# Six weight blocks for the first token half in the second feed-forward, two of them split into the stored-key tile

### What is the reference?

```python
x = x + tanh(g_xattn[1]) * mlstm(layernorm(x), ctx, ctx, Wi, bi, Wf, bf, ln_scale)   # second attention
x = x + tanh(g_ffn[1]) * ffn1(layernorm(x), gate_w, gate_proj, up_proj, down_proj)   # second feed-forward

def ffn1(x, ...):                 # 1024 tokens, 8 experts of 176 columns, top 2
    top_w, sel = top_k(x_flat @ gate_w.T, 2); top_w = softmax(top_w)
    tw = zeros((n, 8)).at[tok_ids, sel].add(top_w)
    g = einsum('nd,efd->enf', x_flat, gate_proj)
    u = einsum('nd,efd->enf', x_flat, up_proj)
    eo = einsum('enf,edf->end', silu(g) * u, down_proj)
    return einsum('end,ne->nd', eo, tw)
```

### What does the change do?

In the second feed-forward six blocks, not four, run for the first token half ahead of the second; the transposes and router products of batches 2 and 3 move from ahead of item 4 to ahead of item 6. Blocks 13 and 14 (its fifth and sixth) leave the ring: their two parts go into the tile of the stored keys, `kst`, in the part of batch 0 and of batch 1, once the second attention's scores of that batch are done. GpSimd splits blocks 12, 13 and 14 within the second attention, after batches 0, 1 and 2 of its loop; before, block 12 was split at the head of the feed-forward, and 13 and 14 inside it. The last attention's keys are then stored in the order 2, 3, 0, 1, and the sixteen steps in which VectorE quantises the context move three items later.

```diff
-EARLY, LATE = (4, 4, 4), 3
-SECOND = (4, 4, 4)
+EARLY, LATE = (4, 6, 4), 3
+SECOND = EARLY
+EXTRA = (13, 14,)
+RING = [w for w in range(WBLOCKS) if w not in EXTRA]
-ROUTING = ({8: (0, 8)}, {0: (0, 4), 4: (4, 4)}, {1: (0, 4), 5: (4, 4)})
+ROUTING = ({8: (0, 8)}, {0: (0, 4), 6: (4, 4)}, {1: (0, 4), 5: (4, 4)})
+K3_ORDER = (2, 3, 0, 1)
+        def weight_parts(w):
+            if w in EXTRA:
+                return [kst[:, EXTRA.index(w), n * BLK:(n + 1) * BLK] for n in range(2)]
+            return whi[:, RING.index(w) % WR, :], wlo[:, RING.index(w) % WR, :]
...
             def split_weights(w):
                 pool.wait_ge(*s_wraw[w % RR].at(w))
-                if w >= WR:
-                    old = w - WR
+                if w in EXTRA and w < FFN_FIRST[2]:
+                    pool.wait_ge(*s.pe_a.at(2, EXTRA.index(w), PAIRS - 1))
+                elif w not in EXTRA and RING.index(w) >= WR:
+                    old = RING[RING.index(w) - WR]
                     part = max(p for p in range(3) if FFN_FIRST[p] <= old)
                     pool.wait_ge(*s.pe_down.at(part, items[part].index((old - FFN_FIRST[part], 1))))
...
             def feed_forward(part):                      # GpSimd
-                if part < 2:
+                if part == 0:
                     split_weights(FFN_FIRST[part] + WR - 1)
...
                 if b:
                     head_rstd(b - 1)
+                if b < B - 1:
+                    split_weights(FFN_FIRST[1] + WR - 1 + b)
...
-                    if part == 1 and 2 <= i < 18:        # VectorE
-                        quantise_context(*divmod(i - 2, 4))
+                    if part == 1 and 5 <= i < 21:
+                        quantise_context(*divmod(i - 5, 4))
                     if part == 1 and i in K3_ITEMS:
-                        keys(3, K3_ITEMS.index(i), "k32")
+                        keys(3, K3_ORDER[K3_ITEMS.index(i)], "k32")
```

More of the change, by code:

```diff
@@ L212, in flamingo @@
         qx = qtmp[:].rearrange("p u (k s) -> p u k s", k=KC)
-        reps = whi[:, 1, :].rearrange("p (j m) -> p j m", j=4)
+        def weight_parts(w):
+            if w in EXTRA:
+                return [kst[:, EXTRA.index(w), n * BLK:(n + 1) * BLK] for n in range(2)]
+            return whi[:, RING.index(w) % WR, :], wlo[:, RING.index(w) % WR, :]
+        reps = weight_parts(25)[0].rearrange("p (j m) -> p j m", j=4)
         def split3(b):
@@ L384, in _ @@
                     sp.dma_start(b3[:], b3_in).then_inc(*s_b3.tick(1))
-                    for b in (0, 1):
-                        load_keys(k3_in, b, b, 4, 32)
+                    for b in K3_ORDER[0:2]:
+                        load_keys(k3_in, b, b % 2, 4, 32)
                 if w == 18:
-                    for b in (2, 3):
-                        sp.wait_ge(*s.k_st.at(3, b - 2))
+                    for b in K3_ORDER[2:4]:
+                        sp.wait_ge(*s.k_st.at(3, b + 2))
                         load_keys(k3_in, b, b % 2, 4, 32)
@@ L613, in hidden @@
                     w = FFN_FIRST[part] + f
+                    high_, low_ = weight_parts(w)
                     if hh == 0:
@@ L622, in hidden @@
                         for k in range(KC):
-                            for wt, xt in ((whi, xTh), (wlo, xTh), (whi, xTl)):
-                                mm = pe.matmul(ps[:, bank, :], wt[:, w % WR, col + k * P:col + (k + 1) * P],
+                            for wt, xt in ((high_, xTh), (low_, xTh), (high_, xTl)):
+                                mm = pe.matmul(ps[:, bank, :], wt[:, col + k * P:col + (k + 1) * P],
                                                xt[:, k, hh * HALF:(hh + 1) * HALF], start=n == 0, stop=n == 5)
@@ L655, in down @@
                         n = 0
-                        for ht, wt in ((hhi, whi), (hlo, whi), (hhi, wlo)):
+                        for ht, wt in ((hhi, high_), (hlo, high_), (hhi, low_)):
                             mm = pe.matmul(ps[:, t // 2, (t % 2) * C:(t % 2 + 1) * C],
-                                           ht[:, i % 3, tt * P:(tt + 1) * P], wt[:, w % WR, 4 * P:BLK],
+                                           ht[:, i % 3, tt * P:(tt + 1) * P], wt[:, 4 * P:BLK],
                                            start=f == 0 and n == 0 and t % 2 == 0,
@@ L1031, in keys @@
                 act.wait_ge(*s_kraw[b % 2].at(b, l == 3))
-                if l == 3 and b == 0:
+                if l == 3 and b == K3_ORDER[0]:
                     act.wait_ge(*s.pe_a.at(2, B - 1, PAIRS - 1))
@@ L1205, in feed_forward @@
                     if part == 1 and i in K3_ITEMS:
-                        keys(3, K3_ITEMS.index(i), "k31")
+                        keys(3, K3_ORDER[K3_ITEMS.index(i)], "k31")
                 if part == 2:
@@ L1442, in split_weights @@
                 pool.wait_ge(*s_wraw[w % RR].at(w))
-                if w >= WR:
-                    old = w - WR
+                if w in EXTRA and w < FFN_FIRST[2]:
+                    pool.wait_ge(*s.pe_a.at(2, EXTRA.index(w), PAIRS - 1))
+                elif w not in EXTRA and RING.index(w) >= WR:
+                    old = RING[RING.index(w) - WR]
                     part = max(p for p in range(3) if FFN_FIRST[p] <= old)
                     pool.wait_ge(*s.pe_down.at(part, items[part].index((old - FFN_FIRST[part], 1))))
-                rounded(whi[:, w % WR, :], raww[:, w % RR, :], s.w_hi.tick(w))
+                high_, low_ = weight_parts(w)
+                rounded(high_, raww[:, w % RR, :], s.w_hi.tick(w))
                 pool.wait_ge(*s.w_hi.at(w))
-                nc.gpsimd.tensor_tensor(wlo[:, w % WR, :], raww[:, w % RR, :], whi[:, w % WR, :].bitcast(F32),
+                nc.gpsimd.tensor_tensor(low_, raww[:, w % RR, :], high_.bitcast(F32),
                                         ALU.subtract).then_inc(*s.w_lo.tick(w))
@@ L1468, in feed_forward @@
                 n = 2 * FFN_BLOCKS[part]
-                if part < 2:
+                if part == 0:
                     split_weights(FFN_FIRST[part] + WR - 1)
-                else:
+                if part == 2:
                     round_tokens(2)
@@ L1475, in feed_forward @@
                     if 2 <= i < n - 1 and items[part][i - 2][1] == 1:
-                        w = FFN_FIRST[part] + items[part][i - 2][0] + WR
-                        if w < WBLOCKS:
-                            split_weights(w)
+                        old = FFN_FIRST[part] + items[part][i - 2][0]
+                        if old not in EXTRA and RING.index(old) + WR < len(RING):
+                            split_weights(RING[RING.index(old) + WR])
                     if part == 1 and i == n - 1:
```

### What did one profiled run look like?

The page is one execution under the profiler, slowest core; times in us unless marked ns, Lnnn a source line. Parts: engine busy times, 40 slices in busy tenths (PEclk is TensorE's granted clock), DMA queues, the critical chain, the costliest instruction groups (busy, mean ns, idle before and its releaser), DMA issues.

```text
span 652.2 us, 11681 instructions
## 1 busy us (share of the span) xinstructions
PE 558.6 (86%) x4353; PEld 429.7 (66%) x4381; DVE 452.5 (69%) x920; ACT 248.2 (38%) x446; POOL 312.4 (48%) x315
## 2 busy tenths in 40 slices
PE   2899999998988888789878999966978998769995
PEld 2666667787874466566557878833647787658773
DVE  2667765367352757877965798787786887767776
ACT  3366554222221455453212333321423454446440
POOL 3475403356539313566453975466361763531321
PEclk9999999899998899998798999998898999999999
DMA  8970000002100000000060262000000100000001
GB/s 237 272 171 28 25 3 2 24 25 73 50 1 22 27 1 1 3 2 7 18 138 0 79 140 83 24 25 24 2 24 1 49 2 1 0 1 3 1 19 50
DMA packets 9336, 27.00 MB, mean 41 GB/s; under 512 B 1984, under 2 KB 2880, under 8 KB 8000
## 3 DMA queue, kind: packets, MB, share of 16 engines
q1 hardware_dynamic: 9280, 26.25, 14.9%
HBM read 25.19 MB, written 1.05 MB: 40 GB/s over the span
## 4 chain that ended last, share of the span: by engine, by line
PE 56%; DVE 27%; POOL 6%; ACT 5%; issue 4%; DMA 0%; DVEq 0%; POOLq 0%; ACTq 0%
PE ps L624 17%; PE ps L657 9%; PE ps L419 3%; DVE stats L1616 2%; PE ps L488 2%; POOL xn L1377 2%; PE ps L454 2%; PE ps L518 2%; PE ps L582 1%; PE ps L432 1%; PE ps L563 1%; POOL rstd L1361 1%; PE ps L901 1%; PE ps L918 1%; PE ps L760 1%
## 5 line engine op out<-in xcount | busy, mean ns | idle before, releaser
L624 PE MATMUL ps<-arena,whi 128*128 128x512 f32 x464 | 164.5, 416 | 8.5 <-DVE tmpf L1902 4.4
L1486 POOL TENSOR_TENSOR arena<-tmpf,arena 128x512 fp32r<-128x512 f32 x58 | 77.5, 1337 | 128.3 <-ACT arena L1026 125.4
L1026 ACT ACTIVATE tmpf<-ps 128x512 f32<-128x512 f32 (+1 forms) x122 | 79.5, 652 | 145.9 <-PE ps L624 101.5
L624 PEld LDWEIGHTS ps<-arena,whi 128*128 128x128 f32 x464 | 91.9, 198 | 28.1 <-issue 4.6
L657 PE MATMUL ps<-whi,arena 128*128 128x256 f32 x464 | 91.5, 295 | 10.8 <-POOL arena L1486 8.6
L624 PE MATMUL ps<-arena,wlo 128*128 128x512 f32 x232 | 94.1, 406 | 0.0
L657 PEld LDWEIGHTS ps<-whi,arena 128*128 128x128 f32 x464 | 76.3, 193 | 13.7 <-POOL arena L1486 11.0
L1361 POOL TENSOR_TENSOR rstd<-ve,half 128x2 f32<-128x2 f32 x32 | 23.2, 724 | 111.1 <-DVE ve L1625 107.3
L657 PE MATMUL ps<-wlo,arena 128*128 128x256 f32 x232 | 65.9, 284 | 0.0
L1902 DVE SCALAR_TENSOR_TENSOR tmpf<-tmpf,ps 128x512 f32<-128x512 f32 x42 | 28.8, 686 | 49.4 <-ACT tmpf L1026 37.0
L1449 POOL TENSOR_TENSOR wlo<-raww,whi 128x768 fp32r<-128x768 f32 x29 | 56.8, 1958 | 2.4
(11 more groups left out here) (261 smaller groups left out, 1150.1 us busy)
## 6 DMA issues: line engine op xcount, KB each, us to landing
raww<-in_wff SPq DMA_DIRECT2D x29, 384.0 KB, 3.0
rawk<-in_k SPq DMA_DIRECT2D x32, 128.0 KB, 4.5
rawk<-in_k SPq DMA_DIRECT2D x16, 256.0 KB, 5.2
x<-in_x SPq DMA_DIRECT2D x4, 256.0 KB, 5.7
ctx<-in_ctx SPq DMA_DIRECT2D x1, 1024.0 KB, 7.2
ctxT<-in_ctxT SPq DMA_DIRECT2D x1, 1024.0 KB, 8.6
out<-x SPq DMA_DIRECT2D x4, 256.0 KB, 2.5
cb<-in_cb SPq DMA_DIRECT2D x1, 640.0 KB, 8.2
```

Source lines behind the costliest of these rows:

```text
L624: mm = pe.matmul(ps[:, bank, :], wt[:, w % WR, col + k * P:col + (k + 1) * P], xt[:, k, hh * HALF:(hh + 1) * HALF], start=n == 0, stop=n == 5)
L1026: return nc.scalar.activation(out_, in_, func, **kw).then_inc(*tick)
L1486: nc.gpsimd.tensor_tensor(hlo[:, i % 3, :], tmpf[:, 2 + i % 2, :], hhi[:, i % 3, :].bitcast(F32), ALU.subtract).then_inc(*s.h_lo.tick(part ...
```

### How long did it take before?

| what | before |
|---|---|
| median of 3 runs | 650.04 us (649.11 to 656.25) |
| the profiled execution | 653.97 us, its span 652.2 us |
| mean granted TensorE clock | 0.968 of full |
| PE busy | 558.6 us (86%) |
| DVE busy | 452.5 us (69%) |
| POOL busy | 312.4 us (48%) |
| ACT busy | 248.2 us (38%) |
| chain that ended last | PE 56%, DVE 27%, POOL 6%, ACT 5%, issue 4% |

### What happened to the run time?

Run time went down by 0.67%.

| | before | with the change |
|---|---|---|
| median, first measurement | 652.52 us (13 runs) | 647.82 us (13 runs) |
| median, second measurement | 654.16 us (23 runs) | 648.32 us (12 runs) |
| ratio, first | | 0.9933, 95% interval 0.9906 to 0.9960 |
| ratio, second | | 0.9931, 95% interval 0.9896 to 0.9966 |
| profiled executions | span 652.2 us, clock 0.968 | spans 652.2 us (clock 0.956) and 646.4 us (clock 0.968) |

The change makes the kernel 0.7% faster: 0.0067 x 650.04 = 4.4 us, interval 2.6 to 6.1 us.

What follows compares the result with a forecast made beforehand. The second feed-forward's start was taken as bound by one chain from VectorE's routing to TensorE's batch 3 transposes, then by TensorE. Sum: 2.1 + 1.1 - 0.5 = 2.7 us faster, so 647.3 us, range 644 to 650.5.

Steps and rivals of the forecast that it cites:

- The idle 2.11 us ahead of the transposes goes: Start of second feed-forward: two more first-half items, about 8.4 us of TensorE work, cover batch 3's token wait; 2.1 us gained.
- The wait for the second routing: Second feed-forward: stays, with the same router products and routing and one item's gate and up products covering it, two items later.
- Moving block 12's split out of the first routing frees 1.1 us: Head of second feed-forward: a small VectorE operation beside the split took 1.30 us, against 0.23 in the second routing.
- The splits in the attention cost 0.5 us and no new wait on TensorE: Second attention: about 3 us of splitting in each of three batches may stretch VectorE operations; 0.5 us allowed, no new wait.
- The context's quantisation has room, three items later: Second feed-forward: VectorE's quantisation of the context fits three items later; no term in the sum.
- The slower case of the prediction: Splits delay attention 1.3 to 3 us in each of two batches; keys and quantisation crowd VectorE late in feed-forward: about 652 us.

### Why was the prediction nearly right, and which step failed?

The forecast was 647.3 us, 2.7 less than before; 0.9933 x 650.04 is 645.7 us, 4.4 less, within the range. The main cause was forecast: two more items of the first token half ahead of the transposes of batch 3 hide the wait for its normalised tokens. It accounts for about half of the gain. With the change but block 12's split where it was, the stretch from the last head power (GpSimd's power in the head statistics of the last batch) to the second half's token weights took 30.50 us, against 23.76 + 8.82 = 32.58 before: 2.08 us. With the old order and all else of the change the kernel took 1.0003 of the time before (0.9971 to 1.0036), against 0.9933 and 0.9931 with the new order.

1. The idle 2.11 us ahead of the transposes goes: held. The wait is gone in the changed kernel, and the stretch is 2.08 us shorter; that the two agree to 0.03 us is in part luck, as 0.26 us of it lie ahead of the items that fill the wait.
2. The wait for the second routing (VectorE's choice of two experts for each token of the second half) stays: held. TensorE idled 2.32 us for it before and 2.28 in the changed kernel's second profile, with a low clock behind it both times (0.66 in the 5 us behind the wait). In the first profile the clock had fallen ahead of it; the idle time was 0.71 us and the clock behind it at full.
3. Moving block 12's split out of the first routing frees 1.1 us: the mechanism held, the size was 1.5 us (routing 7.52 us before, 6.02 with only that split moved, 7.51 with only that split moved back). One stretched operation was counted; one shortly before it had been stretched as well, 0.93 us for 0.43. In the changed kernel's second profile the stretch up to the last head power was 1.2 us shorter. The Trainium skill, "SBUF — State Buffer", section "Who interferes with whom", says that a VectorE instruction with two inputs in SBUF contends with a GpSimd instruction that reads SBUF, for a port pair that is held for a whole instruction, and that a reduction on this chip does not. This trace agrees: the two-input operations ended within 0.3 us behind GpSimd's, and the reduction beside the split kept its 0.42 us.
4. The splits in the attention cost 0.5 us and no new wait on TensorE: held where the clock stayed at full. From the first to the third head power of the attention's batches it took 40.02 us before, and 40.49 to 40.51 in three of the six profiles with the splits of blocks 13 and 14 in it. The other three show 42.23 to 42.26, 2.2 us more than before, as the clock fell behind the first power; in the changed kernel's first profile that was at 266 us, ahead of the split of block 13. In neither profile without these two splits did it fall at that place. Whether they bring the fall about was not tested, so 0.5 us is shown as their cost at full clock only.
5. "The context's quantisation has room, three items later": this step failed, or rather what it left out. The slower case of the prediction did name a crowd of keys and quantisation on VectorE late in the feed-forward, but the sum had no term for it, and nothing was said of GpSimd's splits of the weights of blocks 15 to 18, which the new order packs into four items in a row where they had been spread over six. Two of them meet VectorE's key operations: 3.77 us for 1.85, and 2.80 for 2.35. GpSimd does not catch up between them; TensorE waits 0.46 us and two down products stand 5.44 us apart, not 4.41: 1.03 us. The kernel before had two such meetings as well, of which the first cost TensorE nothing and the second 0.5 us (9.31 us for two items of 8.82). The changed kernel lost another 0.27 us in the item behind, so some 0.8 us were given back. With the key operations three items later the 1.03 us were gone, but a weight load came late behind them and cost 3.72 us of idle time on TensorE.

With the clock at full these steps add up to 2.08 + 1.5 - 0.5 - 0.8 = 2.3 us, and the profiles of the two kernels, the second one of the change, give 2.47 - 0.49 = 2.0 us up to the end of the feed-forward. The first profile of the change gives 3.40 - 2.24 = 1.2 us. Measured twice: 4.4 and 4.5 us, with intervals from 2.2 to 6.8. So some 2 us come from elsewhere, and no step of the prediction stands for them: that the total is so near the forecast is partly luck.

In the profiles they stand behind the feed-forward, in code that the change leaves alone. From its last down product to the end of the span it took 224.0 us before, and 220.8 and 222.1 with the change. One stretch holds 2.3 us: from the start of batch 1's normalisation for the third feed-forward to that of batch 2, five of the six profiles with blocks 13 and 14 split in the attention took 31.4 to 32.0 us; the kernel before, the one with only block 12's split moved, and the sixth, without the fillers, took 34.3. The granted clock tells the two kinds apart. In the three long ones it fell over the unread products just ahead of batch 0's transposes (4.87 us for 3.2), and TensorE then waited 4.1 us for VectorE; in the five short ones it fell earlier and TensorE waited 1.2 to 2.0 us. Why it falls earlier in one kernel than in another stays open. That the kernel without the fillers has the new order and took 34.3, and the one with the old order took 32.0, speaks against a fixed link with the order. No run here isolates it.

### What carries over to other kernels?

Filling a wait with other useful work is worth about the idle time that the chain shows, here 2.1 us; but write down for each engine what the new order packs together, as what was spread over six items may now fall into four. Look at small VectorE operations beside GpSimd's long ones: a 0.23 us operation that shows 1.30 is a wait in disguise, and it counts when it stands on the chain. Moving an operation that a queued DMA waits for moves the loads behind it in that queue. A single profile can mislead: with the old order of items the feed-forward took 123.45 us in its one profile, as short as the changed kernel's, and only twelve timed executions showed that nothing was gained.

### What did the runs show of the hardware?

Thirteen executions of the changed kernel differed by 9.3 us: it took 644.65 us at a mean clock of 0.973, 645.26 at 0.979 and, at the other end, 651.13 at 0.961 and 653.95 at 0.956. What a fall of the clock costs depends on what it meets. At the start of the third feed-forward in the kernel before, TensorE's fillers (the unread products of `keep_clock`, L411) and router products:

```profile
435.71 3.62 PE L411 MATMUL ps<-cb 128*128 128x512 bf16 x16
441.69 0.40 PE L832 MATMUL ps<-cb,late 128*128 128x128 bf16 x4 [2.37 <-POOL late L1423]
...
443.23 4.87 PE L411 MATMUL ps<-cb 128*128 128x512 bf16 x13
...
455.15 1.88 PE L582 MATMUL ps<-wrs,arena 128*128 128x16 f32 x8 [4.08 <-DVE arena L1746]
```

The same in the changed kernel, second profile:

```profile
431.85 5.25 PE L420 MATMUL ps<-cb 128*128 128x512 bf16 x16
437.79 0.40 PE L843 MATMUL ps<-cb,late 128*128 128x128 bf16 x4 [0.69 <-POOL late L1434]
...
439.33 3.19 PE L420 MATMUL ps<-cb 128*128 128x512 bf16 x13
...
448.17 1.33 PE L591 MATMUL ps<-wrs,arena 128*128 128x16 f32 x8 [1.19 <-DVE arena L1762]
```

A fall over the 16 fillers made them 1.6 us longer and cost nothing, since GpSimd was waited for behind them anyway (2.37 us idle became 0.69). A fall over the 13 fillers made them 1.7 us longer ahead of transposes that were due, and VectorE was waited for 4.08 us in place of 1.19.

Unread products on the path are no plain cost. With the 12 fillers taken out around the transposes of the second half the changed kernel took 0.9970 of the time before (0.9937 to 1.0003), against 0.9931 and 0.9933 with them. Without them the same stretch of the feed-forward, from the last head power to the last down product, took 107.37 us, and 106.3 to 106.4 in three profiles with them. Behind the next wait the clock was at half (1.2 GHz) for 4.66 us, and at 0.93 of full in the 15 us behind; with the fillers, in the kernel that also kept block 12's split in its old place, it had been 0.65 and 0.99. The Trainium skill, "TensorE: Matmul & The Clock Gate", section "What's actually happening", says that the throttled clock is the default and that activity releases it; this comparison agrees.
